# Per-chunk norms and scan inputs inside the loop of the first attention, and a barrier-free norm among the expert products

**Profiler page.** One profiled execution on the slowest core, in us unless ns is written; L12 is line 12 of the kernel. 1 busy time (PEld: TensorE's weight loads), 2 busy tenths in 40 slices (PEclk: granted clock), 3 DMA queues, 4 the chain that ended last, 5 costly groups with the idle time before them and its releaser, 6 DMA issues. The chain is left out here.

```text
span 824.6 us, 17405 instructions
## 1 busy us (share of the span) xinstructions
PE 758.6 (92%) x6710; PEld 468.7 (57%) x6719; DVE 504.1 (61%) x944; ACT 416.2 (50%) x1434; POOL 318.8 (39%) x245
## 2 busy tenths in 40 slices
PE   8889999999877798988997899996989999999997
PEld 6678888888652233334473566664543464554646
DVE  5766575666557899996455677775655423323334
ACT  2535463544627688771201999993424234234221
POOL 1356522313222899892803788884010000000000
PEclk9999999999999799999897999999999999999999
DMA  7301532130000000001000000000005543233301
GB/s 192 87 22 52 127 102 86 28 92 14 2 1 1 0 0 1 1 1 51 1 1 0 2 3 3 2 3 12 1 1 121 108 86 62 59 72 74 52 1 51
DMA packets 24364, 32.47 MB, mean 39 GB/s; under 512 B 3466, under 2 KB 18554, under 8 KB 24122
## 3 DMA queue, kind: packets, MB, share of 16 engines
q1 hardware_dynamic: 24282, 31.36, 15.9%
HBM read 29.91 MB, written 1.44 MB: 38 GB/s over the span
## 5 line engine op out<-in xcount | busy, mean ns | idle before, releaser
L1765 ACT ACTIVATE pool<-bank,b 128x512 f32<-128x512 f32 x96 | 66.0, 687 | 117.6 <-PE bank L1024 117.6
L452 POOL TENSOR_TENSOR pool<-pool,rs 128x1024 f32<-128x1024 f32 x32 | 60.7, 1897 | 129.3 <-DVE rs L1186 129.3
L1621 ACT ACTIVATE pool<-bank,nmx 128x128 f32<-128x128 f32 x256 | 89.6, 410 | 8.4 <-DVE nmx L1269 6.7
L1581 ACT ACTIVATE pool<-bank,nmx 128x128 f32<-128x128 f32 x256 | 89.8, 422 | 0.1
L506 POOL TENSOR_TENSOR pool<-pool 128x512 f32<-128x512 f32 x64 | 79.2, 1268 | 15.8 <-DVE pool L1376 15.8
L1024 PE MATMUL bank<-xnT,w 128*128 128x512 f32 x192 | 84.9, 592 | 0.0
L1385 DVE TENSOR_TENSOR_SCAN pool<-bank,pool 128x512 f32<-128x512 f32 x64 | 76.3, 1213 | 1.4 <-POOL pool L506 1.4
L554 POOL MEMSET pool<- 128x2048 f32 x1 | 1.8, 1804 | 192.3 <-PE bank L1040 192.3
L469 POOL TENSOR_TENSOR pool<-pool,rs 128x1024 f32<-128x1024 f32 x32 | 60.6, 1896 | 28.0 <-DVE rs L1295 27.6
L1581 ACT ACTIVATION_READ_ACCUMULATOR pool<-bank,nmx 128x1 f32 x256 | 67.4, 263 | 0.0
L874 PE MATMUL bank<-pool,ident 128*128 128x512 f32 x128 | 65.3, 596 | 0.0
(11 more groups left out here) (201 smaller groups left out, 1482.0 us busy)
## 6 DMA issues: line engine op xcount, KB each, us to landing
pool<-in_ctxT SPq DMA_DIRECT2D x32, 192.0 KB, 4.3
pool<-leaf_rows SPq DMA_DIRECT2D x12, 512.0 KB, 9.7
bselb<-leaf_rows SPq DMA_DIRECT2D x12, 512.0 KB, 10.1
cx<-in_ctx SPq DMA_DIRECT2D x8, 192.0 KB, 2.6
ctxT<-in_ctxT SPq DMA_DIRECT2D x1, 1536.0 KB, 9.8
x_sb<-in_x SPq DMA_DIRECT2D x4, 256.0 KB, 9.5
w<-in_q_w SPq DMA_DIRECT2D x2, 512.0 KB, 4.2
w<-in_k_w SPq DMA_DIRECT2D x2, 512.0 KB, 4.2
```

The lines of the kernel that those rows point to most:

```text
L452: g.tensor_tensor(own, own, rs[:, t % 2, 8 * half:8 * half + 8, None].broadcast_to([P, 8, KEYS]), ALU.mult).then_inc(S_("xa_norm"), 1)
L1581: ex = act.activation(prob[t % 2][:, h, :], ps(g)[:, P * j:P * j + P], ACT.Exp, bias=nmx[:, h:h + 1], accum_out=sm[:, t % 2, h:h + 1])
L1621: ex = act.activation(prob1[t % 2][:, h, :], ps(g)[:, P * m:P * m + P], ACT.Exp, bias=nmx1[:, h:h + 1], accum_out=sm1[:, t % 2, h:h + 1])
L1765: act.activation(hT[g2 % 2][:, k, :], ps(n % 4), ACT.Relu, bias=b1[:, w, k:k + 1]).then_inc(S_("lf_h"), 1)
```

**Timings so far.**

| What | Value |
|---|---|
| median of 3 runs | 824.99 us (824.22 to 827.36) |
| the profiled execution: its own time | 826.54 us |
| its span in the trace | 824.6 us |
| mean granted TensorE clock | 0.973 of full speed |
| busy: TensorE matmul | 758.6 us (92%) |
| busy: VectorE | 504.1 us (61%) |
| busy: ScalarE | 416.2 us (50%) |
| busy: GpSimd | 318.8 us (39%) |

**Computes.**

```python
x = x + _L0_xattn_ref(_layernorm(x), ctx_768, Wq, Wk, Wv, Wo, bo)  # 16 heads of 64
x = x + _L0_attn_ref(_layernorm(x), A_log, Dp, W_xproj, ...)       # selective scan
x = x + _L0_ffn_ref(_layernorm(x), Wr, A, Bw)                      # top 2 of 8 experts
x = x + _L1_xattn_ref(_layernorm(x), ctx_768, mask, Wq, Wk, Wv, Wo) # 16 heads of 8
x = x + _L1_attn_ref(_layernorm(x), W)
x = x + _L1_ffn_ref(_layernorm(x), ...)                            # tree routing
```

```python
proj = x @ W_xproj + b_xproj
delta = jax.nn.softplus(proj[..., :d])
Bm = proj[..., d:d + n]
Cm = proj[..., d + n:]
A_bar = jnp.exp(delta[..., None] * A)
Bx = delta[..., None] * Bm[:, :, None, :] * x[..., None]
# h = A_bar * h + Bx along the sequence; y = sum(h * C) + Dp * x
return y @ W_out + b_out
```

**Change tried.** The second norm is no longer a step of its own: chunks 0 to 2 have their moments, normalised rows, transposes, projections, softplus and the three parts of B and C spread over the iterations of the first attention loop (`due(t, step)` names the chunk whose step is due at tile `t`), each after the chunk's last tile has been added. Chunk 3 has its norm at the start of the scan and its projections and softplus between the first scan steps. The addition of the scan's output bias moves from before the scan to behind GpSimd's last product. The fourth norm goes chunk by chunk among the expert output products and, for chunks 2 and 3, into the start of the second attention loop; the barrier between the two is gone, and so are its filler products. Buffers move so that nothing overlaps, and the expert weights go to memory that is free earlier. The main parts of the diff:

```diff
--- before
+++ after
@@ -52,7 +52,7 @@
     def own_tiles(k):
-        return CT if k == 0 else CT - 1
+        return CT if k in (0, 1, 3) else CT - 1
     def tiles_before(k, c, rest=False):
...
@@ -233,7 +232,19 @@
         def norm_bank(k, c):
-            return (4 if c else 2) if k == 0 else c % 2
+            if k == 0:
+                return 4 if c else 2
+            if k == 1:
+                return 4
+            return (6, 6, 6, 5)[c] if k == 3 else c % 2
+
+        def norm_index(k):
+
+            return 6 if k == 2 else k + 7
+
+        def due(t, step):
+
+            return [c for c in range(3) if t == CH * c + 4 + step]
         def weight_bank(s, p):
@@ -345,12 +356,11 @@
                 else:
                     sp.dma_start(path[:], A["path"]).then_inc(ld["tree"], 16)
                     sp.dma_start(rights[:], A["rights"]).then_inc(ld["tree"], 16)
-            for k in range(2):
-                end_phase(sp, 0)
+            end_phase(sp, 0)
             sp.dma_start(aT, A["aT"]).then_inc(ld["moe"], 16)
             sp.dma_start(bw, A["bw"]).then_inc(ld["moe"], 16)
+            end_phase(sp, 0)
             sp.dma_start(msk8, A["mask"].broadcast_to([P, B * KEYS])).then_inc(ld["msk"], 16)
-            end_phase(sp, 0)
             end_phase(sp, 0)
             sp.dma_start(wqkv, A["wqkv"]).then_inc(ld["wqkv"], 16)
             end_phase(sp, 0)
...
@@ -485,13 +496,7 @@
                 if t < 5:
                     masks(t)
             end_phase(g, 1)
-            layernorm(1)
-
-            g.wait_ge(S_("ln_ev"), 2 * CH + 2)
-            g.wait_ge(ld["scan"], 16 * 7)
-            g.tensor_tensor(x[:], x[:], bout[:, None, :].broadcast_to([P, T, D]), ALU.add).then_inc(S_("x_bias"), 1)
-
-            g.wait_ge(S_("sc_du"), CH)
+
             def weighted(m):
                 g.wait_ge(S_("sc_cn"), m // 4 + 1)
@@ -501,12 +506,19 @@
             for k in range(STEPS):
                 n, c = scan_step(k)
+                if k % HALF == 0:
+                    g.wait_ge(S_("sc_du"), 2 * (k // HALF) + 2)
                 g.wait_ge(S_("sc_bn"), k + 1)
                 wait(g, S_("sc_h"), k - 3)
                 g.tensor_tensor(bxs[k % 4], bn[k % 4], du[:, CW * c:CW * c + CW], ALU.mult).then_inc(S_("sc_bx"), 1)
                 if k >= 2 and by_pool(k - 2):
                     weighted(k - 2)
             weighted(STEPS - 2)
+            g.wait_ge(S_("ln_ev"), 2 * CH + 2)
+            g.wait_ge(ld["scan"], 16 * 7)
+            for c in range(CH):
+                xc = x[:, CT * c:CT * c + CT, :]
+                g.tensor_tensor(xc, xc, bout[:, None, :].broadcast_to([P, CT, D]), ALU.add).then_inc(S_("x_bias"), 1)
             end_phase(g, 1)
             layernorm(2)
@@ -527,11 +539,9 @@
             g.tensor_scalar(mrow, msk8, -1.0, BIG, ALU.add, ALU.mult).then_inc(S_("x1_mask"), 1)
             for n in range(2):
                 g.memset(vs[n], 0.0).then_inc(S_("x1_zero"), 1)
-            end_phase(g, 1)
             g.wait_ge(S_("x1_gmask"), 2)
             masked_keys(0)
             masked_keys(1)
-            layernorm(3)
             for t in range(T):
                 normalise1(t, 0)
                 normalise1(t, 1)
...
@@ -573,6 +583,37 @@
                             pe.wait_ge(S_("ln_xng"), tiles_before(k, c, rest=True) + m - own_tiles(k) + 1)
                         tr = pe.transpose(ps(norm_bank(k, c))[:, P * m:P * m + P], xn[:, c % 2, m, :], ident[:])
                     tr.then_inc(S_("ln_tr"), 1)
+
+            def project_delta(c, b):
+
+                pe.wait_ge(ld["scan"], 16 * 7)
+                pe.wait_ge(S_("ln_ev"), CH + c + 3)
+                pe.matmul(ps(b), wx[:, 0:D], xnT[:, CW * c:CW * c + CW], start=True, stop=True).then_inc(S_("sc_dp"), 1)
+
+            def project_bc(c, b):
+
+                pe.matmul(ps(b)[0:32, :], wx[:, D:D + 32], xnT[:, CW * c:CW * c + CW], start=True,
+                          stop=True).then_inc(S_("sc_bc"), 1)
+
+            def free_late(t):
+
+                for c in due(t, 1):
+                    pe.wait_ge(S_("ln_ev"), CH + c + 3)
+                for c in due(t, 2):
+                    pe.wait_ge(S_("sc_z"), c + 1)
+                for c in due(t, 3):
+                    pe.wait_ge(S_("sc_bcv"), c + 1)
+
+            def late(t):
+
+                if t < CH - 1:
+                    norm_transposes(0, range(t + 1, t + 2))
+                for c in due(t, 1):
+                    norm_transposes(1, range(c, c + 1))
+                for c in due(t, 2):
+                    project_delta(c, 4)
+                for c in due(t, 3):
+                    project_bc(c, 4)
             def xattn0():
...
@@ -706,8 +748,7 @@
                     for c in range(3):
                         values(t - 1, c)
                     project(t - 1)
-                    if t < CH - 1:
-                        norm_transposes(0, range(t + 1, t + 2))
+                    late(t)
             def xattn1():
...
@@ -795,7 +848,7 @@
                 pe.wait_ge(S_("x1_mask"), 1)
                 scores(0, 0)
                 scores(0, 1)
-                keep_busy(5, 14)
+                norm_transposes(3, range(2, 3))
                 scores(1, 0)
                 for t in range(T + 1):
                     scores(t + 1, 1)
@@ -810,36 +863,24 @@
                     turns1(t, 3)
                     scores(t + 2, 0)
                     project(t - 1)
+                    if t == 2:
+                        norm_transposes(3, range(3, 4))
             xattn0()
             end_phase(pe, 2)
-            keep_busy(4, 8)
-            norm_transposes(1)
-            pe.wait_ge(ld["scan"], 16 * 7)
-            pe.wait_ge(S_("ln_ev"), 2 * CH + 2)
+            pe.wait_ge(S_("g1"), 7)
             pe.wait_ge(S_("ddp"), 1)
-            for c in range(CH):
-                xc = xnT[:, CW * c:CW * c + CW]
-                if c >= 2:
-                    pe.wait_ge(S_("sc_d0"), c - 1)
-                pe.matmul(ps(c % 2), wx[:, 0:D], xc, start=True, stop=True).then_inc(S_("sc_dp"), 1)
-                if c >= 2:
-                    pe.wait_ge(S_("sc_r1"), c - 1)
-                pe.matmul(ps(2 + c % 2)[0:32, :], wx[:, D:D + 32], xc, start=True, stop=True).then_inc(S_("sc_bc"), 1)
-            keep_busy(4, 14)
-            pe.wait_ge(S_("sc_hi"), CH)
-            pe.wait_ge(S_("sc_mid2"), CH)
-            pe.wait_ge(S_("sc_lo"), CH)
-            pe.wait_ge(S_("g1"), 7)
-            pe.wait_ge(S_("sc_t"), CH)
-            pe.wait_ge(S_("sc_d0"), CH)
             def spread_b(k):
                 if k >= STEPS:
...
@@ -865,6 +906,9 @@
                 if m < 0:
                     return
+                if m == 0:
+                    pe.wait_ge(S_("sc_z"), CH)
+                    pe.wait_ge(S_("sc_bcv"), CH)
                 if m % HALF == 0:
                     skip(m // HALF)
                 if by_pool(m):
@@ -874,11 +918,15 @@
                 pe.matmul(ps(4 + m % 2), ident[:], hc[scan_slot(m)], start=False,
                           stop=m % HALF >= HALF - 2).then_inc(S_("sc_acc"), 1)
+            pe.wait_ge(S_("sc_bcv"), 3)
             for k in range(4):
                 spread_b(k)
+            for k in range(STEPS + 4):
                 if k == 1:
-                    keep_busy(4, 10)
-            for k in range(STEPS + 4):
+                    norm_transposes(1, range(3, 4))
+                elif k == 2:
+                    project_delta(3, 5)
+                    project_bc(3, 4)
                 spread_c(k)
                 spread_b(k + 4)
                 add_up(k - 4)
@@ -935,12 +983,8 @@
                         mm = pe.matmul(ps(2 + c)[:, P * t:P * t + P], midT[c % 2][:, k, P * t:P * t + P], bw[:, k, :],
                                        start=(k == 0), stop=(k == 3))
                 mm.then_inc(S_("me_y"), 1)
-            keep_busy(6, 10)
-            end_phase(pe, 2)
-
-            keep_busy(6, 12)
-            norm_transposes(3)
-            pe.wait_ge(S_("ln_ev"), 4 * CH + 2)
+                if c >= 2:
+                    norm_transposes(3, range(c - 2, c - 1))
             xattn1()
             keep_busy(5, 4)
             end_phase(pe, 2)
...
                 for c in range(CH):
                     normalise(k, c)
+
+            def chunk_moments(c):
+
+                moments(2 + c, slice(CT * c, CT * c + CT), T + CT * (c + 1))
+
+            def chunk_normalise(c):
+
+                newton(2 + c, slice(CT * c, CT * c + CT))
+                dve.wait_ge(S_("ln_r"), 3 + c)
+                normalise(1, c)
+
+            def rest_bc(c):
+
+                dve.wait_ge(S_("sc_bcv"), c + 1)
+                dve.wait_ge(S_("sc_hi"), c + 1)
+                dve.tensor_tensor(bcr[c % 2], bcr[c % 2], bcs[0:32, CW * c:CW * c + CW], ALU.subtract).then_inc(S_("sc_r1"), 1)
+                dve.wait_ge(S_("sc_r1"), c + 1)
+                dve.tensor_copy(bcs[32:64, CW * c:CW * c + CW], bcr[c % 2]).then_inc(S_("sc_mid2"), 1)
+
```

(217 more changed lines are left out.)

70 lines of the change are left out of this document (21 added, 49 removed).

**Outcome.** Faster: a run takes 0.7% less time than it did.

The changed kernel takes 821.49 us (median of 6, 817.24 to 823.74) against 825.62 us for the kernel before beside it (median of 6, 823.54 to 827.36). The ratio is 0.993, with a 95% interval of 0.9901 to 0.9959: faster by 0.4 to 1.0%, where 810 us, 1.8% less, was forecast, and outside the forecast range of 800 to 820.

A forecast was written before the change was run, and what follows sets the result against it. It held that serial chains at two seams make TensorE and the rest wait, between stages bound by TensorE or VectorE. Net 8.5 us before the scan plus 7 us before the second attention gave 15.5 us: 810 us, range 800 to 820.

The forecast's parts named there:

- the first gain: Between first attention and scan: the serial wait mostly goes, about 25.5 us, before what is paid back.
- 25.5 us go: Last x update to first scan: only barrier, moments and four chunk 3 rows remain, VectorE through near 243.2, not 268.77.
- 9.3 us of TensorE work and 2 us of waits in the loop: First attention loop: three chunks' transposes and projections add 9.3 us on TensorE; 2 us allowed for new waits.
- 4.2 us of VectorE work in the scan, 1.5 us for the bias: Scan: chunk 3's remainders and delta, chunk 2's third part cost about 4.2 us; moved output bias shows perhaps 1.5 us.
- 7 us saved: Expert products into second attention: 10.9 us go, minus transposes of chunks 0 and 1 (1.9 us) and about 2 us.
- priced at 2 us: Second attention loop: chunks 2 and 3 of the fourth norm cost about 2 us there.
- The strongest rival: Attention loop: per-chunk steps stall in-order queues 2.5 us in each of ten tiles, 25 us, giving 834 us; slower 0.08.

The follow-up runs named there:

- the first part alone: Kernel before with only second norm and scan inputs spread per chunk, fourth norm still behind its barrier: 824.59 us against 827.2 us, ratio 0.9965.
- the first place: Changed kernel with 14 filler products put back behind chunk 2's transposes, at the second attention loop's start: 826.17 us against 827.2 us, ratio 0.9997.

**Why the prediction was wrong.**

The direction was right: the change makes the kernel 0.4 to 1.0% faster. The size was wrong: 15.5 us were forecast and 4.1 us measured between the medians.

**The main cause.** The change takes 23.1 us out of the gap between the first attention and the scan, and 21.8 us come back in the two stages that took the work over: the first attention, which TensorE bounds, grows by 13.9 us (192.92 to 206.81) and the scan, which VectorE bounds, by 7.9 us (103.49 to 111.43). At the end of the scan 1.3 us are left of it. With this part of the change alone the kernel took 824.59 us against 827.2 us (ratio 0.9965, interval 0.9939 to 0.999), with a loop of 206.66 us and a scan of 111.2 us, so the cost belongs to this part. The second part, the fourth norm among the expert products, won 11.5 us up to the first maximum of the second attention and had given back 7.1 us at its first x update.

**Where the 15.5 us went.** The prediction knew that most of the first gain would be paid back, but it put 17.0 us on it (9.3 + 2 in the loop, 4.2 + 1.5 in the scan). In the traces the gap gave 2.4 us less than forecast, the loop cost 2.6 us more, the scan 2.2 us more, and the second part gave 4.2 us at the end of its loop instead of 7. These are 10.0 us, so 5.5 of the 15.5 are left. The step that failed first of all is the price of the pieces moved onto VectorE: they were priced at the pace that they have where GpSimd is idle, and beside GpSimd's products they cost 2.8 us more ahead of the scan and 3.1 us more inside it. The 2.6 us of the loop are 1.0 us of waits and 1.7 us of a lower clock.

**"25.5 us go" in the gap ahead of the scan.** Nearly. 23.1 us went. The step that was short is chunk 3's norm: VectorE was expected to need 4.4 us from the last x update, and the scan started 6.9 us behind it. Here GpSimd already works on the first scan products while VectorE makes the rows (VectorE's and GpSimd's timeline of the changed kernel):

```profile
253.30 0.98 DVE L1159 TENSOR_TENSOR lnv<-rstd 128x4 f32<-128x4 f32 x1 [0.68 <-ACT rstd L1642]
...
254.92 3.11 DVE L1173 TENSOR_SCALAR xn<-x_sb,mean,rstd 128x128 f32<-128x128 f32 x4
```

```profile
254.95 2.48 POOL L513 TENSOR_TENSOR pool<-pool 128x512 f32<-128x512 f32 x2 [0.68 <-ACT pool L1813]
```

The four rows take 3.11 us, where four rows take 1.12 us when GpSimd is idle, and a 128x4 step takes 0.98 us where 0.16 us is usual. That step ends at 254.28 us, with GpSimd's first product (253.01 to 254.27).

**"9.3 us of TensorE work and 2 us of waits in the loop."** 13.9 us instead of 11.3 in the trace. The work itself was priced well: three chunks of 1.01 us of transposes and of 1.02 and 1.04 us of projections are 9.2 us. TensorE's timeline over two tiles of the changed kernel, with the projection to delta and that to B and C between output projection and scores:

```profile
111.83 2.06 PE L729 MATMUL bank<-N,pool 128*128 128x128 f32 x17
113.72 1.02 PE L591 MATMUL bank<-xnT,wx 128*128 128x512 f32 x2
114.68 2.96 PE L681 MATMUL bank<-pool 32*128 32x128 f32 x96
...
124.86 2.94 PE L729 MATMUL bank<-N,pool 128*128 128x128 f32 x24
127.73 1.04 PE L595 MATMUL bank<-xnT,wx 128*32 128x512 f32 x2
```

There is no gap around them: scores to scores took 13.91 us and 14.03 us in these tiles, 13.06 us before. With seven eighths of these projections' columns left out the loop took 200.80 us, 4.2 to 4.4 us less than the three whole loops without a slow tile, where 4.8 was worked out. Two things make up the rest. The first is the clock. From 216 to 226 us it was granted at 0.83, against 1.00 in the kernel before, and 48 products that take 2.80 us in other tiles took 4.48 us; with the first part alone one tile did the same, and three variants with this loop had no such tile and took 205.0 to 205.2 us, 12.1 to 12.3 us more than before. So 1.7 us of the 13.9 are a spell that only some executions of this loop have; whether the change makes it more likely is not shown. The second is waiting, about 3 us where 2 were allowed, most of it at the transposes: the tiles in which they come take 15.25, 14.61 and 14.62 us, 2.2, 1.55 and 1.56 us over 13.06, for 1.0 us of transposes each.

**"4.2 us of VectorE work in the scan, 1.5 us for the bias."** This step failed in size. The scan grew by 7.9 us. The bias cost nothing: from the last scan instruction to the first addition it is 5.82 us in both kernels. The late steps of chunks 2 and 3 cost more, as VectorE's timeline shows:

```profile
281.41 0.72 DVE L1199 TENSOR_TENSOR pool<-pool 32x512 f32<-32x512 f32 x1
282.16 1.37 DVE L1201 CAST pool<-pool 32x512 bf16<-32x512 f32 x1
...
287.72 1.64 DVE L1218 TENSOR_TENSOR pool<-pool,xnT 128x512 f32<-128x512 f32 x1
...
295.64 1.76 DVE L1207 TENSOR_TENSOR pool<-pool 32x512 bf16<-32x512 f32 x1
```

In the old place, with GpSimd idle, most of them took 0.42 us (the cast) and 0.69 us. The same step at L1207 takes 0.68 us for chunk 2 and 1.76 us for chunk 3. The six late steps sum to 6.9 us; at 0.42 us for the cast and 0.67 to 0.69 us for the others they would sum to 3.8 us. With five of them cut to 16 of 512 columns the scan took 108.05 us, 3.4 us less, and three of the cut steps still took 1.12 to 1.25 us. They were priced by rows from a stretch in which GpSimd had nothing to do, and were moved into one where it was busy for 57.30 of 60 us in the kernel before. That kernel's own trace has a row that warned of it. The first of its four casts runs while GpSimd adds the output bias (247.20 to 251.72 us):

```profile
250.81 1.19 DVE L1366 CAST pool<-pool 32x512 bf16<-32x512 f32 x1
```

The Trainium skill, "SBUF — State Buffer", section "Who interferes with whom", states that a VectorE instruction with two SBUF inputs, or a copy, cast or tensor_scalar in a two-port mode, shares a port pair with GpSimd, that whoever comes first holds it for the whole instruction, and that instructions with at most one SBUF input outside those modes are free of it. The trace agrees: the scans and the C products, which have one input in PSUM, keep 1.21 and 0.67 us next to the same GpSimd products. No run took GpSimd's products away, so the shared port is the explanation that fits the rows and the page, and not one that was isolated. The remaining 1 us or so lies at the start of the scan, where chunk 3's transposes and projections hold TensorE's queue (VectorE idle for 1.8 us ahead of its fourth scan) at a granted clock of 0.57 from 252 to 264 us.

**"7 us saved" ahead of the second attention.** 4.4 us up to the first x update of the second attention, 4.2 us at its last. With the second part alone it was 3.9 us there and 1.1 us at the last x update, and the kernel took 825.70 us against 827.2 us (ratio 0.9981, interval 0.9959 to 1.0004). The early start came as read: the first maximum moved forward by 11.5 us. What was priced at 2 us costs 7.1 us up to the first x update; from the first maximum to it five variants with the new order took 27.5 to 32.5 us, and the old order 20.4 and 21.0 us. The moments and rows of chunks 2 and 3 stand in VectorE's queue between the maxima that the exponentials wait for. VectorE and GpSimd in the changed kernel:

```profile
437.54 1.29 DVE L1361 TENSOR_REDUCE nmx<-bank 128x4 f32<-128x512 f32 x2 [1.89 <-PE bank L794]
...
445.33 1.78 DVE L1146 SCALAR_TENSOR_TENSOR lnv<-lnv 128x4 f32<-128x4 f32 x1
447.22 0.89 DVE L1151 SCALAR_TENSOR_TENSOR lnv<-lnv 128x4 f32<-128x4 f32 x1
...
454.75 1.75 DVE L1164 TENSOR_SCALAR lnv<-lnv 128x4 f32<-128x4 f32 x1
456.54 0.96 DVE L1166 TENSOR_TENSOR rstd<-rstd,lnv 128x4 f32<-128x4 f32 x1
457.53 1.79 DVE L1173 TENSOR_SCALAR xn<-x_sb,mean,rstd 128x128 f32<-128x128 f32 x4
...
465.08 0.24 DVE L1395 TENSOR_TENSOR x_sb<-bank,x_sb 128x128 f32<-128x128 f32 x1
```

```profile
454.57 1.91 POOL L480 TENSOR_TENSOR pool<-pool,rs 128x1024 f32<-128x1024 f32 x1 [0.89 <-DVE rs L1387]
456.44 2.03 POOL L472 TENSOR_TENSOR pool<-pool,gmask 128x512 f32<-128x512 f32 x2
```

Steps on four numbers per partition take 1.75 and 1.78 us: the one at 454.75 us ends at 456.50, with GpSimd's normalisation at 456.48. Chunk 3's moments and rows occupy VectorE for 3.1 and 4.9 us there, against 0.8 and 1.9 us for chunk 2's, which are free of this.

TensorE's lower clock is the rival, and it stands. The granted clock was 0.50 from 435 to 450 us, after TensorE had waited 3.25 us ahead of 433.3 us, and before another wait of 2.5 us up to 440.0 us. The chain of work that ended last runs through TensorE from 444.2 to 453.0 us, at a mean clock of 0.58, before it runs through VectorE's held-up steps from 454.5 to 459.3 us. The eight score products below took 1.03 us at full clock in the kernel before:

```profile
444.65 1.92 PE L794 MATMUL bank<-pool 32*64 32x512 f32 x8
```

Fillers in TensorE's gaps held the clock at 1.00 for 5 us longer and the first x update came 28.4 us after the first maximum, no sooner; 14 fillers behind chunk 2's transposes only added 5 us. But the clock fell in every run, so how the 7.1 us divide between it, VectorE's held-up steps and their order stays open.

**The strongest rival, stalls of 25 us in the attention loop,** did not come: what the loop took beyond the added work is about 5 us, 1.7 us of it the lower clock.

**The medians.** The trace pair shows 9.1 us and the medians 4.1. Of the 9.1 us, 3.6 lie in the first and last stretch, which hold the same work in both kernels, and 5.5 in those that the change touches. The last stretch took 257.0 us in the trace after, 259.0 in the trace before and 260.8 to 262.3 us in six further kernels, which have parts of the change or small edits to it and the same work in this stretch, so the trace after is a short one. The six executions after differ by 6.5 us and go with the mean clock (817.24 and 818.0 us at 0.969, the others at 0.958 to 0.964); where in the slower ones of these six the clock is low no trace shows.

**What to carry to other kernels.**

Moving a serial stretch into a neighbouring loop gains its latency but not its work: subtract the full length of every piece that lands on the engine that bounds the loop, which here returned 21.8 of 23.1 us (20.1 without the spell of lower clock). Price a VectorE step by rows from a stretch in which GpSimd is as busy as in the new place: a cast of 0.42 us became 1.37 us, and cutting it to 16 columns still left 1.19 us. As a consequence that no run here tried, small statistics steps should go where GpSimd is idle or behind the reductions that others wait for, not between them. Compare stretches that hold the same work first: here 3.6 of the 9.1 us between two traces lay in them.

**What the hardware showed unexpectedly.**

- The length of VectorE's steps on SBUF data beside GpSimd's products is no longer set by their size alone: 128x4 took 1.75 to 1.78 us instead of 0.16 to 0.17, and 32x16 took 1.19 us. Beside the same products, instructions that read PSUM kept their 0.67 and 1.21 us.
- GpSimd is slowed as well: its 128x512 product took 1.27 us as a rule and 1.74 us at 287.07 us, 0.07 us behind the start of VectorE's 0.68 us step on `delta`. With the product of `du` behind that step cut to 16 columns it still took 1.74 us, so it is the step on `delta` that goes with it.
- The granted clock fell within a loop in which TensorE is busy for 130.15 of 135 us: 0.83 from 216 to 226 us, which lengthened one tile by 1.7 us. Three variants with the same loop show no such tile.
- Fourteen filler products took 5.4 us where the granted clock had fallen to 0.50 and 3.2 us where it was 1.00. With them in the first place the time was 826.17 us, ratio 0.9997 to the kernel before.
